# Value products of a transformer block with values stationary and scaled probabilities moving, layer norm in pieces, masks made on ScalarE, and a new order of work

## The edit

The value products of a pair of heads now have the 128 columns of the pair's values (high or low half) as the stationary side and the transposed probabilities of the pair's two units as the moving side, 256 columns at a time. The result comes out with the values' dimension on the partitions; of each 128x256 result the two blocks on the diagonal (64 rows of one head with that head's 128 columns) are read. The transpose of the values, the intermediate tiles `pv_parts` and `vals` and their join on GpSimd go away. The probabilities are multiplied by the reciprocal denominator on ScalarE before they are transposed. There are eight groups of products in place of twelve units. The second layer norm is cut into calls of its own, half of its normalised row is written by ScalarE, and for s = 1 the reciprocal root starts from ScalarE's square root with one Newton step in place of three. Masks are made by ScalarE as int16, the output bias is prepared by ScalarE and VectorE near the start, and all four engines have new lists; TensorE's is shown below.

```diff
+GROUPS = [(0, _p, _p // 2 * 2, _p % 2) for _p in range(PAIRS)] + [(1, _p, N_EARLY + 2 * _p, 0) for _p in range(PAIRS)]
+N_GROUPS = len(GROUPS)
...
             def tail_diagonal(u):
 
-                pool.wait_ge(exp_done, u + 1)
+                pool.wait_ge(den_ready, u + 1)
                 if u >= 2:
-                    pool.wait_ge(pv_full, u - 1)
+                    pool.wait_ge(pv_full, 2)
                 for i in range(2):
-                    last = G.tensor_scalar(diag[:, u % 2, i, :], ident[:], tail_e[:, u, i:i + 1], None, ALU.mult)
+                    last = G.tensor_scalar(diag[:, u % 2, i, :], ident[:], tail_e[:, u, i:i + 1], r_den[:, u, i:i + 1],
+                                           ALU.mult, ALU.mult)
                 last.then_inc(diag_ready, 1)
...
             weight_lo(8)
             weight_lo(9)
             weight_lo(10)
+            weight_lo(11)
+            pool.wait_ge(s_ready, 1)
             multiply_mod(0)
-            pool.wait_ge(s_ready, 1)
-            weight_lo(11)
             multiply_mod(1)
             multiply_mod(2)
             multiply_mod(3)
             multiply_mod(4)
...
+            act.wait_ge(bo_zeroed, 1)
+            for r in (0, 32):
+                act.dma_start(ga_row[BO + r:BO + r + 1, :], b_o).then_inc(bo_loaded, 16)
             act.dma_start(bqk[:], b_qk).then_inc(small_loaded, 16)
             act.dma_start(bv[:], b_v).then_inc(small_loaded, 16)
+            act.wait_ge(bo_loaded, 32)
+            COPY(bo_r[BO:P, :], bo_rows).then_inc(bo_hi, 1)
             act.wait_ge(s_full, 1)
             A(s_row[:], ps[:, 0:2, :].rearrange("p b c -> p (b c)"), ACT.Silu).then_inc(s_ready, 1)
             act.wait_ge(consts, 2)
             A(rt[:, 0:1], eps_col[:], ACT.Sqrt)
+            act.wait_ge(qpos_loaded, 16)
+            A(tail_e[:, 0, :], qpos[:], ACT.Copy, scale=-1.0).then_inc(query_negated, 1)
+            act.wait_ge(kpos_full, 1)
+            act.wait_ge(query_negated, 1)
+            for n, b in enumerate((0, 0, 1)):
+                A(mask[:, n, :], ps[:, 2, EARLY * b:EARLY * b + EARLY], ACT.Relu, bias=tail_e[:, 0, b:b + 1]
+                  ).then_inc(masks_ready, 1)
...
+            def normalise_half(s):
+
+                act.wait_ge(norm_shift, s + 1)
+                A(xn2[:, s, 512:], x_own[:, s, 512:], ACT.Identity, bias=rt[:, s:s + 1], scale=rs[:, 1, s:s + 1]
+                  ).then_inc(xn2_by_act, 1)
+
+            def root_table():
+
+                A(ve[:, 3:4], eps_col[:], ACT.Sqrt)
+
+            def variance_root():
+
+                act.wait_ge(mv_ready, 2)
+                A(ve[:, 1:2], mv[:, 1:2, 1], ACT.Sqrt, bias=eps_col[:]).then_inc(root_ready, 1)
...
-            def denominator_sums(u):
-                act.wait_ge(exp_done, u + 1)
-                for i in range(2):
-                    last = A(den[:, u, i:i + 1], tail_e[:, u, i:i + 1], ACT.Identity, bias=sums[:, u, i:i + 1],
-                             scale=float(TAIL_KEYS))
-                last.then_inc(den_sum, 1)
+            def scale_probs(u):
+                act.wait_ge(den_ready, u + 1)
+                n = len(UNITS[u][1])
+                for i in range(n):
+                    c = slice(S // n * i, S // n * (i + 1))
+                    last = A(probs[:, u % PROBS, c], probs[:, u % PROBS, c], ACT.Copy, scale=r_den[:, u, i:i + 1])
+                last.then_inc(probs_scaled, 1)
 
             def probs_hi(u):
                 act.wait_ge(pt_full, u + 1)
                 if u >= PT_RING:
-                    act.wait_ge(pv_full, u - PT_RING + 1)
+                    act.wait_ge(pv_full, group_of(u - PT_RING) + 1)
                 COPY(pt_h[:, u % PT_RING, :], ps[:, 2 + u % 2, :]).then_inc(pt_hi, 1)
-
-            def normalise_values(u):
-                act.wait_ge(pv_full, u + 1)
-                act.wait_ge(den_ready, u + 1)
-                if u >= 2:
-                    act.wait_ge(vals_ready, u - 1)
-                for i in range(len(UNITS[u][1])):
-                    last = A(pv_parts[:, u % 2, i].rearrange("p a d -> p (a d)"), ps[:, 6 + u % 2, P * i:P * i + P],
-                             ACT.Copy, scale=r_den[:, u, i:i + 1])
-                last.then_inc(pv_evac, 1)
...
-            def transposed_values_hi(n):
-                act.wait_ge(vt_full, n + 1)
-                for s, bank, p in vt_group(n):
-                    last = A(vt_h[:, s, p, :], ps[:, bank, P * p:P * p + P], ACT.Identity, bias=bv[:, p:p + 1])
+            def group_hi(g):
+                act.wait_ge(pv_full, g + 1)
+                s, p, _, _ = GROUPS[g]
+                for i in range(2):
+                    rows = slice(HD * i, HD * i + HD)
+                    last = A(vt_h[rows, s, p, :], ps[rows, 6 + g % 2, P * i:P * i + P], ACT.Identity, bias=bv[rows, p:p + 1])
                 last.then_inc(vt_hi, 1)
...
-            def layer_stats(t0, n):
-
-                V.drain()
-                for t in range(t0, t0 + n):
-                    V.bn_aggr(mv[:, t, :], stats[:, t])
-                V.drain()
-                c = slice(t0, t0 + n)
+            def norm_stats(t):
+
+                V.drain()
+                V.bn_aggr(mv[:, t, :], stats[:, t])
+                V.drain()
+                c = slice(t, t + 1)
                 V.tensor_scalar(ve[:, c], mv[:, c, 1], EPS, None, ALU.add)
                 V.tensor_scalar(hv[:, c], mv[:, c, 1], EPS, -0.5, ALU.add, ALU.mult)
                 V.drain()
                 V.tensor_scalar(rs[:, 0, c].bitcast(I32), ve[:, c].bitcast(I32), -0.5, 1597463007.0, ALU.mult, ALU.add)
-                V.drain()
-                for it in range(3):
-
-                    y, y2 = rs[:, it % 2, c], rs[:, (it + 1) % 2, c]
-                    V.tensor_scalar(rt[:, c], y, y, hv[:, c], ALU.mult, ALU.mult)
-                    V.drain()
-                    V.tensor_scalar(y2, rt[:, c], 1.5, y, ALU.add, ALU.mult)
-                    V.drain()
+
+            def norm_step(t, it):
+
+                c = slice(t, t + 1)
+                y, y2 = rs[:, it % 2, c], rs[:, (it + 1) % 2, c]
+                V.drain()
+                V.tensor_scalar(rt[:, c], y, y, hv[:, c], ALU.mult, ALU.mult)
+                V.drain()
+                V.tensor_scalar(y2, rt[:, c], 1.5, y, ALU.add, ALU.mult)
+
+            def norm_by_root(t):
+
+                c = slice(t, t + 1)
+                V.drain()
+                V.bn_aggr(mv[:, t, :], stats[:, t]).then_inc(mv_ready, 1)
+                V.drain()
+                V.tensor_scalar(hv[:, c], mv[:, c, 1], EPS, -0.5, ALU.add, ALU.mult)
+                dve.wait_ge(root_ready, 2)
+                V.reciprocal(rs[:, 0, c], ve[:, c])
+                norm_step(t, 0)
...
             def denominators(u):
                 s, heads = UNITS[u]
+                dve.wait_ge(exp_done, u + 1)
                 if s:
-                    dve.wait_ge(exp_done, u + 1)
                     V.reciprocal(r_den[:, u, 0:1], sums[:, u, 0:1]).then_inc(den_ready, 1)
                 else:
-                    dve.wait_ge(den_sum, u + 1)
+                    V.scalar_tensor_tensor(out=den[:, u, :], in0=tail_e[:, u, :], scalar=float(TAIL_KEYS), in1=sums[:, u, :],
+                                           op0=ALU.mult, op1=ALU.add)
+                    V.drain()
                     V.reciprocal(r_den[:, u, :], den[:, u, :]).then_inc(den_ready, 1)
...
-            def transposed_values_lo(n):
-                dve.wait_ge(vt_hi, n + 1)
-                for s, bank, p in vt_group(n):
-                    last = V.scalar_tensor_tensor(out=vt_l[:, s, p, :], in0=ps[:, bank, P * p:P * p + P],
-                                                  scalar=bv[:, p:p + 1], in1=vt_h[:, s, p, :].bitcast(F32),
+            def group_lo(g):
+                dve.wait_ge(vt_hi, g + 1)
+                s, p, _, _ = GROUPS[g]
+                for i in range(2):
+                    rows = slice(HD * i, HD * i + HD)
+                    last = V.scalar_tensor_tensor(out=vt_l[rows, s, p, :], in0=ps[rows, 6 + g % 2, P * i:P * i + P],
+                                                  scalar=bv[rows, p:p + 1], in1=vt_h[rows, s, p, :].bitcast(F32),
                                                   op0=ALU.add, op1=ALU.subtract)
                 last.then_inc(vt_lo, 1)
...
-                layer_stats(s, 1)
-                for kh in range(2):
-                    c = slice(512 * kh, 512 * kh + 512)
-                    V.tensor_scalar(xn2[:, s, c], x_own[:, s, c], mv[:, s, 0:1], rs[:, 1, s:s + 1], ALU.subtract,
-                                    ALU.mult).then_inc(xn2_ready, 1)
+                c = slice(s, s + 1)
+                V.drain()
+                V.scalar_tensor_tensor(out=rt[:, c], in0=mv[:, c, 0], scalar=-1.0, in1=rs[:, 1, c], op0=ALU.mult,
+                                       op1=ALU.mult).then_inc(norm_shift, 1)
+                V.tensor_scalar(xn2[:, s, 0:512], x_own[:, s, 0:512], mv[:, s, 0:1], rs[:, 1, c], ALU.subtract,
```

(255 more changed lines are left out.)

158 lines of the change are left out of this document (60 added, 98 removed).

## The program it belongs to

```
mod = silu(c) @ wmod                       # six rows of 1024: sa, ca, ga, sb, cb, gb
h = layernorm(x) * (1 + ca) + sa
q, k, v = split(h @ w_qkv.T + b_qkv)       # 8 heads of 64
scores[f, t] = k[f] . q[t], masked with -10000 where f > t
attn = softmax(scores, axis=-2)              # over f, the keys
vals[t] = sum_f attn[f, t] * v[f]
x = x + ga * (vals @ w_o.T + b_o)
h = layernorm(x) * (1 + cb) + sb
x = x + gb * ((silu(h @ W_gate.T) * (h @ W_up.T)) @ W_down.T)   # D = 1024, D_FF = 2752
```

## The kernel as it stood

| | before |
|---|---|
| time, median of 3 runs | 341.44 us (341.25 to 342.47) |
| the profiled execution's own time | 340.83 us |
| span of the profiled (slowest) core | 338.8 us |
| spans of the 8 cores | 336.1 to 338.8 us |
| PE busy | 318.7 us, 94% of the span |
| DVE busy | 241.5 us, 71% |
| ACT busy | 182.4 us, 54% |
| POOL busy | 71.3 us, 21% |
| mean granted TensorE clock of the eight cores | 0.970 to 0.979 |

### One profiled run, no edit

One profiled execution on the slowest core, in us unless ns is written; L12 is line 12 of the kernel. 1 busy time (PEld: TensorE's weight loads), 2 busy tenths in 40 slices (PEclk: granted clock), 3 DMA queues, 4 the chain that ended last, 5 costly groups with the idle time before them and its releaser, 6 DMA issues.

```text
span 338.8 us, 4711 instructions; the slowest of 8 cores (336.1 to 338.8 us)
## 1 busy us (share of the span) xinstructions
PE 318.7 (94%) x1684; PEld 266.0 (79%) x1684; DVE 241.5 (71%) x411; ACT 182.4 (54%) x336; POOL 71.3 (21%) x56
## 2 busy tenths in 40 slices
PE   6999899989999978988999999999999999999994
PEld 2778688668769767788988888888888888888882
DVE  2999896499197998476977777777656666666625
ACT  3274547695788596207844455555544455555420
POOL 1000302999677973200000000000000000000003
PEclk9999999979999995599999999999999999999999
DMA  7999999979992578411769788978854656600003
GB/s 181 311 334 317 337 338 313 340 262 284 315 317 80 190 257 237 153 36 62 212 232 268 246 262 238 264 242 267 260 195 147 206 183 195 190 0 2 0 0 124
DMA packets 20191, 71.10 MB, mean 210 GB/s; under 512 B 2628, under 2 KB 2628, under 8 KB 20168
## 3 DMA queue, kind: packets, MB, share of 16 engines
q1 hardware_dynamic: 19730, 70.79, 65.9%
q10 hardware_dynamic: 438, 0.02, 0.1%
HBM read 69.75 MB, written 1.05 MB: 209 GB/s over the span
## 4 chain that ended last, share of the span: by engine, by line
PE 66%; DVE 14%; ACT 6%; issue 4%; POOL 3%; DVEq 3%; DMA 3%; SPq 0%; ACTq 0%; POOLq 0%
PE ps L1364 21%; PE ps L1368 11%; PE ps L1065 9%; PE ps L1066 8%; PE ps L1067 8%; DVE raw L746 5%; POOL aw_l L317 3%; DMA x_other<-x_in 3%; DVEq L800 2%; PE ps L1268 2%; ACT ht_h L458 2%; PE ps L1187 1%; PE ps L1186 1%; DVE ht_l L809 1%; PE ps L1247 1%
## 5 line engine op out<-in xcount | busy, mean ns | idle before, releaser
L752 DVE TENSOR_TENSOR mlp_w<-raw,mlp_w 128x1024 fp32r<-128x1024 f32 x63 | 77.9, 1238 | 14.9 <-ACT mlp_w L421 14.9
L1364 PE MATMUL ps<-h,mlp_w 128*128 128x512 f32 x312 | 77.8, 391 | 0.3 <-ACT gb_row L556 0.3
L421 ACT CAST mlp_w<-raw 128x1024 fp32r<-128x1024 f32 x65 | 68.0, 1048 | 0.0
L1364 PEld LDWEIGHTS ps<-h,mlp_w 128*128 128x128 f32 x312 | 57.2, 188 | 11.8 <-ACT gb_row L556 0.7
L1368 PEld LDWEIGHTS ps<-h,mlp_w 128*128 128x128 f32 x312 | 42.6, 190 | 3.1
L399 POOL TENSOR_TENSOR y_sb<-y_sb,x_own 128x512 f32<-128x512 f32 x2 | 2.6, 1277 | 195.5 <-DVE y_sb L1055 195.5
L1368 PE MATMUL ps<-h,mlp_w 128*128 128x256 f32 x312 | 43.5, 282 | 0.0
L746 DVE SCALAR_TENSOR_TENSOR raw<-raw,s_row 128x1024 f32<-128x1024 f32 x28 | 39.6, 1437 | 0.0
L668 ACT COPY g_part<-ps 128x256 f32<-128x256 f32 x21 | 7.8, 372 | 50.4 <-PE ps L1368 49.1
L1065 PE MATMUL ps<-mlp_w,a_h 128*128 128x512 f32 x84 | 33.1, 394 | 0.0
L1066 PE MATMUL ps<-mlp_w,a_h 128*128 128x512 f32 x84 | 32.9, 392 | 0.0
(11 more groups left out here) (172 smaller groups left out, 614.4 us busy)
## 6 DMA issues: line engine op xcount, KB each, us to landing
raw<-w_mlp SPq DMA_DIRECT2D x65, 512.0 KB, 4.8
raw<-w_mod SPq DMA_DIRECT2D x48, 512.0 KB, 9.1
raw<-w_qk SPq DMA_DIRECT2D x8, 512.0 KB, 13.5
raw<-w_v SPq DMA_DIRECT2D x4, 512.0 KB, 12.5
raw<-w_o SPq DMA_DIRECT2D x4, 512.0 KB, 10.2
x_other<-x_in SPq DMA_DIRECT2D x2, 512.0 KB, 6.6
x_own<-x_in SPq DMA_DIRECT2D x2, 512.0 KB, 7.4
y_out<-y_sb SPq DMA_DIRECT2D x4, 256.0 KB, 2.1
```

Of the source, the lines that this page charges most:

```text
L421: COPY(split_of(n)[0], slot(("w", n))).then_inc(w_hi, 1)
L752: V.tensor_tensor(lo, slot(("w", n)), hi.bitcast(F32), ALU.subtract).then_inc(lo_dve, 1)
L1364: mm(ps[:, bank, :], wh[:, c], h2[:, k].rearrange("p s a t -> p (s a t)"), start=k == 0, stop=False)
```

## Forecast, written ahead of the run

From about 157 us TensorE is bound by its own unchanged products; attention sets when that starts. 341.4 - 2 (GpSimd) - 2 (TensorE work) - 2 (layer norm) - 2 (slow stretch) + 2 (costs) gives about 335.5 us, range 329.5 to 342.

## Measured

Slower: a run takes 2.5% more time than it did.

The changed kernel takes 350.11 us (median of four; 348.74 to 351.19) against 341.44 us for the kernel before, measured beside it (median of three; 341.25 to 342.47). The ratio is 1.0247, 95% interval 1.0222 to 1.0272: slower by 2.5%. Times and ratios here are of fast runs alone; a fourth run of the kernel before, in the chip's slow state, took 359.83 us.

What follows compares the result with a forecast made beforehand.

Steps and rivals of the forecast that it cites:

- GpSimd makes the last value weight ready 1.5 to 2.3 us earlier: In GpSimd's list, the last value weight's low half goes ahead of a modulation-tile multiply; counted as 2 us gained.
- TensorE has 2 us less to do in the value products: In attention, 12.3 us of value products and transposes become 9.1 us; diagonal products grow about 1 us, leaving 2 us gained.
- The second layer norm and a shorter slow stretch behind it give 4 us: Around 120 to 128 us, an earlier normalised row gains 2 us; a shorter half-clock stretch after it gains 2 us.
- Against this stand 2 us for more small operations on VectorE and the scaling on ScalarE: In attention, twice the small low-half value operations and scaling between exponent and transpose cost about 2 us.
- The strongest way to the other side: In attention, scaling and reciprocal starve TensorE, a second 0.50-clock stretch follows, about 346 us; slower by over 0.5%: 0.11.

## Review

### Why the prediction was wrong

**The main cause.** The changed kernel takes 350.1 us, 2.5% more than the one before, because VectorE's multiplications of modulation tiles (tiles of `wmod` times the silu row, both in SBUF) wait for GpSimd's operations on the same memory. In the profiled execution the worst takes 14.7 us instead of 1.2 us on four of eight cores, and VectorE's list, the masks, maxima and low halves behind it, stands still with it. TensorE then idles for 13 us on the slowest core. With one wait that holds GpSimd back until that tile is done, the changed kernel takes 341.7 us (1.003 of the kernel before). With waits that part all four of VectorE's last such tiles from GpSimd's work it takes 335.6 us (0.986). The four tiles together follow the time: 18.4 us on the slow cores of the changed kernel, 10.8 us with one wait, 4.9 us with all, and 8.8 us in the kernel before.

**Where it came from.** The kernel before had the same two kinds of operation side by side, but the joins of the values stood between GpSimd's large operations. The new products make the joins needless, and the new list puts six large operations in a row, with VectorE's tile starting beside the first. That it was the joins that let VectorE in is argued and not shown: in the kernel before, the tile of 3.4 us started with the first of two multiplies and got in between them, where no join stands, and joins were never put back into the changed kernel. The twelve joins cost GpSimd 5.2 us, and it was busy for only 21% of the span, so dropping them looked like work saved on an idle engine and nothing more.

The Trainium skill, "SBUF — State Buffer", section "Who interferes with whom", says that a VectorE instruction with two SBUF inputs contends with a GpSimd instruction that reads SBUF, and that one with at most one SBUF input, outside the 2-port performance modes, does not. The traces agree: tiles with the silu row in SBUF took up to 14.7 us, those with it in PSUM 1.22 us beside the same kind of GpSimd work. Its section "Summary: rules for kernel authors" has the later instruction block "until the first finishes". On four cores of this kernel the tile waited for six GpSimd instructions, on the other four for one, so the measurement goes beyond that sentence.

**Point by point.**

- *GpSimd makes the last value weight ready 1.5 to 2.3 us earlier, and 2 us of that reach the end.* The first half is right: the first block of values leaves ScalarE at 69.4 to 70.8 us, before at 72.1 to 73.4 us. The swap in GpSimd's list has only a part in that: a multiply of 2.4 us is gone from before the weight, but GpSimd then waits 0.97 us for ScalarE. The second half did not show: TensorE waits 1.3 to 5.3 us for the last block of values between 84 and 100 us, and in the kernel before not at all. Beside GpSimd's one wait, an order of the modulation tiles in which the first values left at 71.6 to 73.3 us took 341.15 us, and one in which they left at 69.0 to 70.2 us took 341.65 us.
- *TensorE has 2 us less to do in the value products.* Right in its terms: one product of 256 columns goes in 0.12 us. TensorE's whole busy time fell by 7.3 us, but a matmul at half clock counts about twice (such a product goes in 0.21 us right behind the 13 us of idling), so not all of that is work.
- *The second layer norm and a shorter slow stretch behind it give 4 us.* Right, in sum: from its first transpose to the long MLP products the median core takes 31.5 us, where it took 35.5 us.
- *Against this stand 2 us for more small operations on VectorE and the scaling on ScalarE.* This is the step that failed. The operations named were counted, but the modulation tiles were taken to cost what they cost before, and nobody's wait for GpSimd was in the sum. The missing term is 8.5 us for one tile (7.4 us by the ratios) and 6.0 us for the three others. Part of it was there before: the same four tiles took 2.1, 1.2, 2.0 and 3.4 us on core 3, 3.9 us more than four undisturbed ones.
- *The strongest way to the other side: the scaling starves TensorE, 346 us.* The side was right, and a new stretch at clock 0.50 came (112 to 120 us on the slowest core), but the mechanism was another. The kernel that never overlaps keeps every scaling and reciprocal and runs in 335.6 us.

The forecast, which had no such term, was 335.5 us, and the kernel without the overlap takes 335.6 us. That is luck, since that kernel also sheds the 3.9 us of waiting that the kernel before still has. If these count in full, the rest of the change is worth 341.4 - 3.9 - 335.6, about 2 us as an estimate, and not the 5.9 us of the forecast. Most of the other 4 us are missing ahead of the second layer norm: its first transpose comes at 126.4 us on the median core without overlap and at 129.3 us in the kernel before, 2.9 us earlier with 3.9 us less to wait for. The profile before held the warning: VectorE's modulation tiles had a mean of 1437 ns there while its other operation of the same size, the low halves of the MLP weights, had 1238 ns, and the mean hid single tiles of 3.4 us at 115 us. A mean above the best of its form was the line to open.

**What stays open.** Why the tile was let in after one GpSimd operation on four cores and only after six on the others. On the slowest core it started 0.26 us after GpSimd's first operation, on two of the quick ones 0.25 us. What the waits would give the kernel before was not tried. Nor is GpSimd all that parts the cores: without overlap they still span 326.7 to 333.8 us. The four slower ones (330.6 us and more) wait 2.7 to 3.4 us for the last block of values between 84 and 100 us, the four quicker ones 1.1 to 1.8 us. The earlier order of the modulation tiles brings that wait to 1.3 or 1.4 us on every core where GpSimd has no added wait, but it was not tried without overlap.

### What to carry to other kernels

Before an operation or a wait is taken out of GpSimd's list, look at what VectorE does beside it: an engine that is idle most of the time can still hold up another one. Where VectorE takes two inputs from SBUF and GpSimd reads there too, part them with a semaphore or move one input to PSUM, and compare the most, and not the mean, of each group of equal instructions. When cores that run the same program drift apart, compare that group core by core: here the long tile was on exactly the cores that spanned 342.9 us and more, and the slowest core sets the time.

### What the runs showed of the hardware

- A VectorE instruction of 1.2 us waited 13.5 us through six GpSimd instructions in a row, on 4 of 8 cores of the changed kernel and, with the modulation tiles earlier, on 3 of 8, with the same program on all.
- Let in between two GpSimd operations, it costs both: three GpSimd multiplies that take 6.95 us alone take about 9.0 us when two tiles get in between (core 3 of the changed kernel).
- The granted clock fell to 0.50 in the 13 us in which TensorE had nothing to do, and was back at 1.00 in the window from 128 us on, after some microseconds of work.
